# Last edge stage and last node stage of a four-layer graph network in one program

### What is the reference?

```python
def _L3_gnn_ref(x, edge_index, enc_w, enc_b, sig_w, sig_b, msg_w, msg_b, agg_w, agg_b, dec_w, dec_b):
    n = x.shape[0]
    h = x @ enc_w + enc_b
    sig = h @ sig_w + sig_b
    sig = sig / jnp.maximum(jnp.linalg.norm(sig, axis=-1, keepdims=True), 1e-12)
    msg = jax.nn.relu(h @ msg_w + msg_b)
    src, dst = (edge_index[0], edge_index[1])
    scores = jnp.sum(sig[src] * sig[dst], axis=-1)
    ...
    e = jnp.exp(scores - smax[src])
    denom = jax.ops.segment_sum(e, src, num_segments=n)
    w = e / denom[src]
    comm = jax.ops.segment_sum(w[:, None] * msg[dst], src, num_segments=n)
    combined = jax.nn.relu(jnp.concatenate([h, comm], axis=-1) @ agg_w + agg_b)
    return combined @ dec_w + dec_b
...
h = jnp.maximum(_layernorm(x, axis=-1), 0.0)
x = x + _L3_gnn_ref(h, ...)
```

### Which lines change?

`edges3` and `nodes3` become one program, `edges3_nodes3`, without a clearing of semaphores and a meeting of the engines between them. The node buffers are views of the first 41 of the 49 groups of `dst_rows_ahead`; the node stages' PSUM banks are those of the edge stages, seen through one tensor of eight banks. The rows of the first eight node groups load once edge group 40 is normalised, their sums once every scatter has landed, each with a semaphore of its own. `roots_of_stats` runs at edge group 24 in place of the end. The node stages themselves (`inverse`, `add_sums`, `finish`, `turn`, `first_map`, `turn_hidden`, `project`, `norm`, `copy`, `hidden`, with lags and order) stay as they were in `nodes3`, which is removed.

```diff
@@ -294,8 +295,7 @@
             g.ahead = ahead.enter_context(nc.sbuf_tensor("dst_rows_ahead", [P, ET, D], F32))
             g.gathered_ahead = [ahead.enter_context(nc.semaphore(f"gathered_ahead{k}")) for k in range(2)]
             nodes2(nc, g)
-            edges3(nc, g)
-        nodes3(nc, g, out)
+            edges3_nodes3(nc, g, out)
 
 
 def zero_chunks(t, count):
@@ -1843,7 +1843,7 @@
                     (3, stage_key(dve, s, g.src, turned=False)), (2, moment),
                     (3, known_rows(dve, s, g)), (3, compare), (3, add_weight), (4, message), (4, nodes_moment)], RING)
                 dve.wait_ge(nodes_counted, EDGE_GROUPS)
-                roots_of_stats(dve, all_steps, g.stats, g.rstd, g.shift, all_w)
+                roots_of_stats(dve, all_steps, g.stats, g.rstd, g.shift, all_w, None)
 
             @block.tensor
             def _(pe):
...
+SPACE_GROUPS = 41
+
+
+class Space:
+
+
+    def __init__(self, flat):
+        self.flat, self.at = flat, 0
+
+    def take(self, *shape):
+        n = math.prod(shape)
+        view = self.flat[:, self.at:self.at + n]
+        self.at += n
+        names = "abc"[:len(shape)]
+        return view.rearrange("p ({}) -> p {}".format(" ".join(names), " ".join(names)),
+                              **dict(zip(names[1:], shape[1:])))
+
+
+def edges3_nodes3(nc, g, out):
...
-        across, sigs, mid = s.ps("p_across", 1), s.ps("p_sig", 1), s.ps("p_mid", 1)
-        turned, tail = s.ps("p_turned", 2), s.ps("p_tail", 2)
+        banks = s.ps("banks", 8)
+        across, sigs, mid = banks[:, 0:1, :], banks[:, 1:2, :], banks[:, 2:3, :]
+        turned, tail = banks[:, 3:5, :], banks[:, 5:7, :]
         names = ("ones_set", "shift_ready", "h_normed", "h_turned", "h_copied", "sig_ready", "msg_map", "msg_relu",
                  "agg_map", "messages_ready", "dot_ready", "exp_ready", "norm_steps", "sig_steps", "dot_steps",
...
+        space = Space(g.ahead[:, :, :].rearrange("p t d -> p (t d)"))
+        n_x = space.take(NR, J, D)
+        n_t3 = space.take(NR, J, D + 1)
+        n_base = space.take(NR, J, D)
+        n_done = space.take(NR, J, D)
+        n_h = space.take(2, J, D)
+        n_hT = space.take(2, GROUP)
+        n_pre = space.take(2, J, D)
+        n_mid = space.take(2, GROUP)
+        assert space.at <= SPACE_GROUPS * J * D
+        n_inv = sb("inv_weight", [P, 2, J])
+        n_guard = sb("guard", [P, J])
+        p_map, p_mid, p_out, p_turned = banks[:, 0:2, :], banks[:, 3:5, :], banks[:, 5:7, :], banks[:, 7:8, :]
+        (n_inv_steps, base_ready, n_normed, n_h_turned, n_h_copied, mapped, pre_ready, mid_turned, mid_ready, projected,
+         out_ready, rooted) = (
+            sem(n) for n in (
+                "inv_steps", "base_ready", "n_normed", "n_h_turned", "n_h_copied", "mapped", "pre_ready", "mid_turned",
+                "mid_ready", "projected", "out_ready", "rooted"))
+        loaded = [sem(f"loaded{b}") for b in range(NR)]
+        loaded3 = [sem(f"loaded3{b}") for b in range(NR)]
+        stored = [sem(f"stored{b}") for b in range(NR)]
+
         with nc.Block() as block:
+            @block.sync
+            def _(sp):
+                def rows(t, i, b, parts=P):
+                    return t[bass.ds((NR * i + b) * GROUP, parts * J), :].rearrange("(p j) d -> p j d", j=J)
+
+                def load(i, b):
+                    sp.dma_start(n_x[:, b, :, :], rows(g.X[3], i, b)).then_inc(loaded[b], 16)
+
+                def load_sums(i, b):
+                    sp.dma_start(n_t3[:, b, :, :], rows(g.T[3], i, b)).then_inc(loaded3[b], 16)
+
+                def reload(i, b):
+
+                    grp = NR * i + b
+                    if isinstance(i, int) and grp + NR >= NODE_GROUPS:
+                        return
+                    sp.wait_ge(n_normed, grp + 1)
+                    sp.wait_ge(base_ready, grp + 1)
+                    sp.wait_ge(pre_ready, grp + 1)
+                    load(i + 1, b)
+                    load_sums(i + 1, b)
+
+                def store(i, b):
+                    last = isinstance(i, int) and NR * i + b == NODE_GROUPS - 1
+                    n = LAST_P if last else P
+                    sp.wait_ge(out_ready, NR * i + b + 1)
+                    sp.dma_start(rows(out, i, b, n), n_done[0:n, b, :, :]).then_inc(stored[b], 16)
+
+                sp.wait_ge(normed, SPACE_GROUPS)
+                for b in range(NR):
+                    load(0, b)
+                sp.wait_ge(s.scattered, 16 * J * EDGE_GROUPS)
+                for b in range(NR):
+                    load_sums(0, b)
+                pipeline(sp, NODE_GROUPS, [(3, reload), (5, store)], NR, NODE_GROUPS // NR - 1)
+                for b in range(NR):
+                    sp.wait_ge(stored[b], 16 * len(range(b, NODE_GROUPS, NR)))
+
             @block.gpsimd
             def _(pool):
                 pool_edges(pool, s, g, 3, used=(h_turned,), lead=8, extra=5)
+
+                def add_bias(i, b):
+                    grp = NR * i + b
+                    pool.wait_ge(loaded[b], 16 * (i + 1))
+
+                    if later(i, b, NR):
+                        pool.wait_ge(out_ready, NR * (i - 1) + b + 1)
+                    pool.tensor_tensor(n_base[:, b, :, :], n_x[:, b, :, :], g.decb[:, :, :],
+                                       ALU.add).then_inc(base_ready, 1)
+
+                pipeline(pool, NODE_GROUPS, [(0, add_bias)], NR, NODE_GROUPS // NR - 1)
...
+                def roots_of_rows(i, b):
+
+                    if RING * i + b == EDGE_GROUPS // 2:
+                        roots_of_stats(dve, all_steps, g.stats, g.rstd, g.shift, all_w, rooted)
+
                 in_turn(EDGE_GROUPS, [
-                    (4, stage_key(dve, s, g.src)), (2, moment),
+                    (0, roots_of_rows), (4, stage_key(dve, s, g.src)), (2, moment),
                     (4, roots_alone), (4, cosines), (4, known_rows(dve, s, g)), (2, factors),
                     (4, select(dve, s, across, e, exp_ready)), (3, signatures)], RING)
-                roots_of_stats(dve, all_steps, g.stats, g.rstd, g.shift, all_w)
+
+                inv_chain = Chain(n_inv_steps, 2)
+
+                def inverse(i, b):
+
+                    grp = NR * i + b
+                    dve.wait_ge(loaded3[b], 16 * (i + 1))
+                    inv_chain.begin()
+                    inv_chain.done(dve.tensor_scalar(n_guard[:, :], n_t3[:, b, :, D], 1e-37, None, ALU.max))
+                    inv_chain.wait(dve, grp)
+                    inv_chain.done(dve.reciprocal(n_inv[:, b % 2, :], n_guard[:, :]))
+                    inv_chain.end()
+
+                def add_sums(i, b):
+
+                    grp = NR * i + b
+                    dve.wait_ge(n_inv_steps, 2 * (grp + 1))
+                    dve.wait_ge(mapped, grp + 1)
+                    if later(i, b, 2):
+                        dve.wait_ge(mid_turned, grp - 1)
+                    for j in range(J):
+                        ins = dve.scalar_tensor_tensor(out=n_pre[:, b % 2, j, :], in0=n_t3[:, b, j, 0:D],
+                                                       scalar=n_inv[:, b % 2, j:j + 1],
+                                                       in1=p_map[:, b % 2, j * P:(j + 1) * P], op0=ALU.mult,
+                                                       op1=ALU.add)
+                    ins.then_inc(pre_ready, 1)
+
+                def finish(i, b):
+                    grp = NR * i + b
+                    dve.wait_ge(stored[b], 16 * i)
+                    dve.wait_ge(base_ready, grp + 1)
+                    dve.wait_ge(projected, grp + 1)
+                    dve.tensor_tensor(n_done[:, b, :, :], p_out[:, b % 2, :].rearrange("p (j c) -> p j c", j=J),
+                                      n_base[:, b, :, :], ALU.add).then_inc(out_ready, 1)
+
+                pipeline(dve, NODE_GROUPS, [(2, add_sums), (1, inverse), (4, finish)], NR, NODE_GROUPS // NR - 1)
...
+                def turn_rows(i, b):
+                    grp = NR * i + b
+                    pe.wait_ge(n_normed, grp + 1)
+                    pe.wait_ge(n_h_copied, grp)
+                    for j in range(J):
+                        ins = pe.transpose(p_turned[:, 0, j * P:(j + 1) * P], n_h[:, b % 2, j, :], g.ident[:, :])
+                    ins.then_inc(n_h_turned, 1)
+
+                def map_rows(i, b):
+                    grp = NR * i + b
+                    pe.wait_ge(n_h_copied, grp + 1)
+                    if later(i, b, 2):
+                        pe.wait_ge(pre_ready, grp - 1)
+                    else:
+                        pe.wait_ge(s.equal_ready, EDGE_GROUPS)
+                        pe.wait_ge(sig_steps, 4 * EDGE_GROUPS)
+                    for j in range(J):
+                        ins = pe.matmul(p_map[:, b % 2, j * P:(j + 1) * P], n_hT[:, b % 2, j * P:(j + 1) * P],
+                                        g.Wtop[:, :], start=True, stop=True)
+                    ins.then_inc(mapped, 1)
+
+                def turn_hidden(i, b):
```

(137 more changed lines are left out.)

### What did one profiled run look like?

How to read it: one execution, slowest core, us unless ns; L and a number is a source line. 1 busy time by engine, 2 the same in 40 slices (tenths; PEclk the granted TensorE clock), 3 DMA queues, 4 the chain that set the end, 5 groups by cost and what they waited for, 6 DMA issues and landing times. The chain is left out here.

```text
span 4154.3 us, 68524 instructions
## 1 busy us (share of the span) xinstructions
PE 3104.2 (75%) x17971; PEld 2547.2 (61%) x17971; DVE 2853.2 (69%) x12349; ACT 2164.1 (52%) x4662; POOL 2716.5 (65%) x2270
## 2 busy tenths in 40 slices
PE   1553333337776899869999999799996788774899
PEld 1543333336665666646666666589996677664798
DVE  3876666459998999955555555456664788865577
ACT  1332222225555888855554455366664555542798
POOL 6777777867777555775666667523344788887443
PEclk9666666657777999989999999999998788986899
DMA  9444444467777889845666666577774233333786
GB/s 334 93 92 92 91 92 91 74 158 217 214 219 187 230 227 230 252 151 122 145 153 146 148 152 153 108 234 245 244 246 151 46 43 42 43 42 33 244 273 230
DMA packets 440752, 653.10 MB, mean 157 GB/s; under 512 B 75786, under 2 KB 229534, under 8 KB 439288
## 3 DMA queue, kind: packets, MB, share of 16 engines
q1 hardware_dynamic: 282344, 468.85, 34.8%
q0 software_dynamic: 156800, 154.58, 25.0%
q10 hardware_dynamic: 1296, 26.16, 1.5%
HBM read 364.71 MB, written 284.62 MB: 156 GB/s over the span
## 5 line engine op out<-in xcount | busy, mean ns | idle before, releaser
L752 POOL DMA_INDIRECT sums<-edges_total,edges_scatter_to x588 | 931.2, 1584 | 341.7 <-issue 182.4
L738 POOL DMA_INDIRECT edges_rows<-sums,src_index x588 | 576.8, 981 | 207.5 <-issue 173.2
L919 PE MATMUL edges_p_tail<-edges_msg,edges_equal 128*128 128x256 f32 (+1 forms) x1960 | 386.8, 362 | 85.8 <-DVE edges_equal L901 47.7
L919 PEld LDWEIGHTS edges_p_tail<-edges_msg,edges_equal 128*128 128x128 f32 x1960 | 346.5, 223 | 164.2 <-DVE edges_equal L901 71.3
L752 POOL DMA_INDIRECT sums<-held_rows,edges_scatter_to x196 | 323.6, 1651 | 178.1 <-DMA sums<-held_rows,edges_scatter_to 113.2
L155 DVE BATCH_NORM_STATS2 edges_stats<-edges_rows 128x6 f32<-128x128 f32 x852 | 190.2, 282 | 345.9 <-DMA edges_rows<-in_x,dst_index 255.3
L1047 PE MATMUL edges_p_turned<-ident,edges_rows 128*128 128x128 f32 x196 | 54.2, 431 | 481.3 <-ACT edges_rows L205 481.3
L2258 POOL DMA_INDIRECT dst_rows_ahead<-sums,dst_index x196 | 185.3, 946 | 326.8 <-SPq L2243 276.3
L205 ACT ACTIVATE edges_rows<-edges_rows,edges_shift,edges_rstd 128x128 f32<-128x128 f32 x852 | 341.8, 480 | 92.9 <-DMA x_src<-edges_rows 58.4
L1047 PEld LDWEIGHTS edges_p_turned<-ident,edges_rows 128*128 128x128 f32 x196 | 34.6, 214 | 490.6 <-ACT edges_rows L205 490.6
L1823 DVE SCALAR_TENSOR_TENSOR edges_m<-edges_weights_across,eW1w,edges_p_first 128x512 f32<-128x512 f32 x98 | 73.3, 747 | 263.0 <-PE edges_p_first L1867 263.0
(11 more groups left out here) (311 smaller groups left out, 9041.5 us busy)
## 6 DMA issues: line engine op xcount, KB each, us to landing
sums<-zeros SPq DMA_DIRECT2D x192, 264.0 KB
nodes_x<-sums SPq DMA_DIRECT2D x196, 256.0 KB, 2.9
nodes_t<-sums SPq DMA_DIRECT2D x98, 512.0 KB, 3.6
sums<-late_first_zeros ACTq DMA_DIRECT2D x9, 2838.0 KB, 36.3
sums<-zeros SPq DMA_DIRECT2D x192, 133.0 KB
sums<-zeros SPq DMA_DIRECT2D x192, 132.0 KB
edges_t<-sums SPq DMA_DIRECT2D x98, 258.0 KB, 4.4
nodes_t<-sums SPq DMA_DIRECT2D x98, 258.0 KB, 3.0
```

The lines of the kernel that those rows point to most:

```text
L738: pool.indirect_dma_start(rows[:, grp % s.ring, j, :], None, of[:, :], bass.IndirectOffsetOnAxis(ap=index[:, grp * J + j:grp * J + j + 1], ...
L752: pool.indirect_dma_start(table[:, :], bass.IndirectOffsetOnAxis(ap=s.to[:, at, j:j + 1], axis=0), s.total[:, at, j, :], None, compute_op= ...
L919: ins = pe.matmul(to(j), pairs(s.equal[:, b % 2, :], k)[:, j * P:(j + 1) * P], messages(k), start=(k == j), stop=(k == J - 1))
```

### How fast was the old version?

| What | Value |
|---|---|
| median of 3 runs | 4154.42 us (4154.11 to 4163.5) |
| the profiled execution, its own time | 4155.98 us |
| its span in the profile | 4154.3 us |
| busy, share of the span | PE 75%, PEld 61%, DVE 69%, ACT 52%, POOL 65% |
| granted TensorE clock, mean | 0.862 |
| `edges3`, last scatter issued | 3844.86 us |
| `nodes3`, first load issued | 3855.68 us |

### What did the forecast say?

Bounds in turn: GpSimd issuing gathers and scatters up to 3800 us, a drain to the last landing, then a node stage TensorE fills. A gain of 12.2 us, less 0 to 1 for contention, gave about 4142 us, range 4136 to 4149.

### Faster or slower?

New time over old: 0.9971, so close to no change.

| | before | after |
|---|---|---|
| median, first set of executions | 4159.09 us (11 runs, 4154.11 to 4166.79) | 4148.49 us (11 runs, 4133.2 to 4155.94) |
| ratio after / before | | 0.9971, 95% interval 0.9961 to 0.998 |
| the changed kernel run again on another occasion | 4161.04 us (17 runs) | 4141.0 us (8 runs), ratio 0.9962, 0.9949 to 0.9975 |
| profiled execution, its own time | 4155.98 us | 4151.19 us |
| span, mean granted clock | 4154.3 us, 0.862 | 4149.4 us, 0.859 |

So the change gives 8 to 16 us by the first set (1 - 0.998 and 1 - 0.9961 of 4159.09 us), and 10 to 21 us by the second. Executions of one kernel spread over 12 to 23 us, and the two profiled spans differ by 4.9 us. Such a spread hides an effect of a few us, so the traces are compared by stretches whose ends are instructions.

What follows compares the result with a forecast made beforehand.

Steps and rivals of the forecast that it cites:

- nearly even chances: Whole kernel, against the 0.3% bound: faster 0.50, same 0.46, slower 0.04.
- first sum 12.2 us earlier: Start of node stage: sums' loads leave at 3849.1, land about 3.1 us later, first VectorE sum near 3852.7, not 3864.94.
- the boundary was counted as one block: Between edge and node stages: program boundary removed whole; before, the first node load waits until 3855.68 us, last landing about 3849.1.
- TensorE's slow clock "takes about as much back": Node stage start: one transpose and map less saves some 3 us; the clock ramp, covering later groups, takes about that back.
- up to 4 us more: Node stage start: if TensorE, kept busier, leaves its half clock earlier, up to 4 us more come back.
- moving the roots is sum zero: Tail to edge group 24: about 11 us of VectorE moves; a GpSimd delay of about 2 us leaves the tail and returns.
- early row loads cost up to 1 us: End of the edge stage: early row loads may cost the last scatters up to 1 us.
- The feared slowdown: Edge stage: roots and early loads hold back GpSimd, some 22 root operations each stalling issues, giving 4168 us; slower 0.04.

### Why the prediction came true, and which of its steps did not

**Main cause.** The kernel became faster, 4159.09 to 4148.49 us (ratio 0.9971, 0.9961 to 0.998), because the seam between the two stages is 15.3 us shorter: from the issue of the last scatter to the last VectorE sum of the kernel it took 305.62 us before and 290.31 after. Two causes share this. With one program and the roots moved, but the rows loaded after the last landing as before, the stretch was 296.34 us: 9.3 us. Loading and preparing the rows early gave the other 6.0. Of the 9.3 us, 7.4 are that the first load leaves earlier after the last scatter; 0.75 come from rows that have a semaphore apart from their sums, and 1.1 lie after the first sum, where the clock came back sooner. Most of the 7.4 us is GpSimd's DRAIN at the end of a program: it took 6.42 us in the kernel before, started after the last landing, with the other engines waiting at its end. The same DRAIN put alone into the changed kernel delayed the first load of the sums by 6.44 us and lengthened the stretch by 6.9. The program boundary's other parts are small: a second boundary with nothing in it delayed the first load by 0.90 us and the stretch by 1.0. The two together, 7.34 us, are the whole delay.

**The time.** Forecast were 4142 us, 12 us less than 4154.42; measured were 10.6 us less by medians and 12.1 us by the ratio (0.0029 of 4159.09), with 8 to 16 us as its interval. A second set of executions gave 4141.0 against 4161.04 us, ratio 0.9962, 10 to 21 us. That 12.1 meets the forecast's 12.2 so closely is luck: the seam itself, read from the traces, gave 15.3 us, and both lie inside the interval. The 4148.49 us lie close to the upper end of the range, 4149, since the median of the kernel before was itself 4.7 us higher with all 11 runs than with its first three. The forecast gave nearly even chances to a gain above and below 0.3%; that bound lies inside the interval, so they are not settled.

**Step: first sum 12.2 us earlier.** The forecast put together the last landing, a load of 3.1 us and two short operations, 7.8 us after the issue of the last scatter. Measured were 7.5 in place of 20.1, so 12.6 us earlier. The terms were off by more than their sum. The first load of sums left 3.5 us after that issue, not 4.2, and its sums were in use 2.8 us later, not 3.1. The two operations took 1.27 us, not 0.5: the first (`TENSOR_SCALAR` on 4 values per row) took 1.02 us where it took 0.17 before. GpSimd's eight additions of the bias, one about every 1.23 us, had started at 3858.54 us, and the small operation ended at 3862.26, just as the third of them did (3862.23). That lies on the path, about 0.85 us, and the two shorter terms hid it.

**Step: the boundary was counted as one block.** The forecast took the time to the first load, 10.8 us, as the price of the seam and did not ask what filled it. That was enough for the sum. It would have misled anyone who tried to save it by fewer semaphores: clearing and meeting cost about 1 us. Where all engines meet, DRAINs took 7 ns on SyncE, 14 on ScalarE and 40 on GpSimd. The Trainium skill, page "VectorE: DVE Perf Modes", section "The DRAIN you can't avoid", speaks of boilerplate DRAINs of about 12 ns on all five engines, from what runs ahead of and behind a kernel; those of the meeting are of that order here. GpSimd's DRAIN at the end of a program with indirect transfers is another matter, 6422 ns.

**Step: TensorE's slow clock "takes about as much back".** This failed. The forecast held that one transpose and one map less in front of the node stage, some 3 us, would be taken back, since the slow clock would then cover later groups; so the lead at the first sum would be all. It named up to 4 us more as possible if the clock came back sooner. The lead at the first sum was 12.6 us and at the end 15.3: from the first sum to the last it took 285.54 us before and 282.81 after, 2.7 less. The slow spell did not reach further into the node stage. Before the change TensorE restarted at 3860.94 us after 26.4 idle us, and the granted clock stayed at 0.50 (1.2 GHz) for some 11 us of node work, until 7.2 us after the first sum. After it, TensorE had worked on the first rows until about 3856.6, restarted at 3863.69, and the clock was at 1.00 (2.4 GHz) less than 4 us later, 5.0 us after the first sum.

The traces tell roughly what each share is worth. With late rows and the clock back 0.8 or 1.2 us after the first sum (the changed kernel with rows loaded late, and the kernel before with twenty transposes added in the idle time ahead of the node rows), first to last sum took 284.40 and 284.46 us. With early rows and the clock back 0.4 us ahead of the first sum (the roots moved back to the end) it took 281.56. A clock that came back 5 to 6 us later cost 1.1 us with late rows (285.54) and 1.3 with early ones (282.81), about 0.2 us for each. An estimate from these single traces: the shorter slow spell, 2.2 us of it, gave about 0.5 of the 2.7 us, and the early transposes and maps the rest. In the kernel before, the twenty transposes made the whole stretch 1.7 us shorter. The Trainium skill, page "TensorE: Matmul & The Clock Gate", section "Part 1: The HAM clock gate", says that the gate follows how busy TensorE has been; the trace agrees in that the clock fell to 0.50 in the idle stretch and came back with work. When exactly it comes back isn't settled here: with rows loaded late TensorE restarted after 15.8 idle us and also had its full clock about 5 us later.

**Step: moving the roots is sum zero.** This held within what can be told. The forecast took the roots' cost to GpSimd, about 2 us, to move with them. Before the change one scatter beside the first root operations took 3.45 us in place of 1.57. With the roots at group 24 one gather took 2.48 us in place of about 1, most of the stage took about 1.1 us longer, and no scatter of the tail was slowed. With the roots back at the end a tail scatter took 3.44 us again, and the first sum came equally early (7.45 us). What is left, 1 to 3 us between single traces, goes together with when the clock rises and falls in the tail; which of the two brings about the other isn't shown. The Trainium skill, page "GPSIMD Engine Reference", section "Key points", says that GpSimd shares its SBUF interfaces with VectorE and contends with VectorE instructions that have two SBUF inputs. The trace agrees for the first three operations, `TENSOR_TENSOR` from two SBUF inputs, strided statistics, 0.85 us each, beside which the 3.45 us and the 2.48 us stand. It shows much less for the later root operations, which also read two SBUF inputs, 0.57 us each: beside them scatters took 1.55 to 1.92 us.

**Step: early row loads cost up to 1 us.** No delay was seen: the eight loads left from 3685.54 us on, GpSimd's issues beside them kept their 0.30 us gaps, and the edge stage of the changed kernel (634.6 and 635.6 us) lies inside what kernels with the old order show (633.1 to 636.5).

**The feared slowdown**, roots stalling GpSimd at each of some 22 operations, did not come: there are 18 in the trace, and only an issue beside the first three, on the strided statistics, took more than 0.4 us longer.

### What carries over to other kernels?

Where a stage boundary shows a gap, look at the queue view of the line that ends the stage before pricing it: here one engine's DRAIN was 6.42 of the 10.8 us from the last scatter to the first load, and a merge of the two programs moved it to where it runs beside other work. Give inputs that are ready at different times semaphores of their own (0.75 us here). Once there is no boundary, have all that needs no result of the last transfers done ahead of them (another 6.0 us here), and let only their loads wait. When whole times spread by 12 us or more, compare stretches between two instructions: they repeated to 0.2 us in two traces of the changed kernel, where the clock also came back at the same place.

### What did the runs show of the hardware that was not expected?

- GpSimd's DRAIN at the end of a program that issued indirect transfers took 6.42 us though all of them had landed, 7.76 us when it came 270 us after the last of them, and 1.37 us at the end when another DRAIN had been placed before. In the kernel before, the node program's own DRAIN, with no indirect transfers in it, took 1.37 us too. Here 6.42 + 1.37 = 7.79, so it looks like a debt that is paid once. What the engine does in that time isn't shown by the traces.
- VectorE and GpSimd hinder each other both ways: a scatter's issue 3.45 us in place of 1.57 beside VectorE's `TENSOR_TENSOR`, and a tiny VectorE operation 1.02 to 1.16 us in place of 0.17 beside GpSimd's `TENSOR_TENSOR`. In the changed kernel the first such operation ended at 3862.26 us, just as the GpSimd addition then running did (3862.23); beside no addition it took 0.16 to 0.19 us.
- The last edge stage took 632.1 to 636.5 us in eight traces. In the four traces with 633.1, 633.6, 634.1 and 632.1 us the clock was at 0.50 for 13.7 us in one spell of the tail, in the four with 634.3 to 636.5 us for 17.1 us. The longer spell and the longer stage go together; that one causes the other was not tested.
